# Layer 1 of a graph network: the difference as two accumulating products, the pair sum on VectorE

## The edit

The difference is no longer formed. The product with W_hp is made from the own rows, and a second product, of the sums with the negated W_hp, is accumulated on it in the same bank. The two identity products of the pair are gone; VectorE adds the two gated parts in SBUF, and its sum of the rest now reads that instead of a PSUM bank. The copy of the indices moves ahead of the twelve gate reductions. GpSimd takes the root of group g-2 ahead of the gathers of a turn, where it took that of g-1 behind them, and this instruction carries the gathers' wait, so that the small addition that did is gone.

```diff
--- before.py
+++ after.py
@@ -102,6 +102,7 @@
         wabs = sb("wabs", [P, D])
         wk = sb("wk", [P, 3, D])
         wk_in = sb("wk_in", [P, 3, D])
+        wh_neg = sb("wh_neg", [P, D])
         own2 = sb("own2", [P, P])
         bcol = sb("bcol", [P, 5])
 
@@ -227,7 +228,6 @@
         h1g = sb("h1g", [P, 2, TG, D])
         h2g = sb("h2g", [P, 2, TG, W])
         accg = sb("accg", [P, TG, D])
-        uT = sort_area[:, 1024:1536].rearrange("p (t n) -> p t n", t=TG)
         ay = sort_area[:, 4096:5632].rearrange("p (k t n) -> p k t n", t=TG, k=3)
         outg = sort_area[:, 5632:6656].rearrange("p (s t n) -> p s t n", s=2, t=TG)
         dot_junk = nat_area[:, 0:3 * TG * D // 2].bitcast(f16).rearrange("p (k t n) -> p k t n", k=3, t=TG)
@@ -367,7 +367,6 @@
         hT_sb = sem("l1_hT_copied")
         yT_ps = sem("l1_yT_ready")
         yT_sb = sem("l1_yT_copied")
-        u_rdy = sem("l1_uT_ready")
         xi_ps = sem("l1_own_products_ready")
         xl_ps = sem("l1_low_products_ready")
         xh_ps = sem("l1_high_products_ready")
@@ -753,9 +752,11 @@
                                                  in_=e_sum[:, 0:D], in_offset=None, bounds_check=last_row,
                                                  compute_op=ALU.add).then_inc(g_sct, 16)
                     pool.wait_ge(g_sct, 16 * k + (16 * NC + 16))
-            def l1_rstds(g, s):
+            def l1_rstds(g, s, indices=False):
                 if not (isinstance(g, int) and g < 2):
                     pool.wait_ge(out_rdy, g - 1)
+                if indices:
+                    pool.wait_ge(gidx1, g + 6)
                 pool.wait_ge(var1, g + 1)
                 nc.gpsimd.tensor_tensor(rstd_o[:, s], vare[:], minus_half[:], ALU.pow).then_inc(rstd1, 1)
 
@@ -763,10 +764,17 @@
                 gathers(g, g % 2, h1_d, P, TG, gat1, gidx1)
 
             def l1_step(g, s4):
-                if not (isinstance(g, int) and g + 3 >= NG):
-                    gathers(g + 3, 1 - s4 % 2, h1_d, P, TG, gat1, gidx1)
-                if not (isinstance(g, int) and g == 0):
-                    l1_rstds(g - 1, 1 - s4 % 2)
+                s = s4 % 2
+                more = not (isinstance(g, int) and g + 3 >= NG)
+                if not (isinstance(g, int) and g < 2):
+                    l1_rstds(g - 2, s, more)
+                if more:
+                    if isinstance(g, int):
+                        pool.wait_ge(gidx1, g + 4)
+                    for t in range(TG):
+                        nc.gpsimd.indirect_dma_start(out=gx[:, 1 - s, t, 0:D], out_offset=None, in_=h1_d,
+                                                     in_offset=bass.IndirectOffsetOnAxis(ap=gidx[:, 1 - s, t:t + 1], axis=0),
+                                                     bounds_check=last_node, oob_is_err=False).then_inc(gat1[1 - s], 16)
 
             for g in range(4):
                 l1_step(g, g)
@@ -775,6 +783,7 @@
                     l1_step(4 * i + s, s)
             for g in range(4 * ((NG - 3) // 4), NG):
                 l1_step(g, g % 4)
+            l1_rstds(NG - 2, 0)
             l1_rstds(NG - 1, 1)
 
 
@@ -1281,14 +1290,6 @@
                                                       accum_out=dots[:, k, t:t + 1])
                 last.then_inc(dots_rdy, 1)
 
-            def l1_high(g):
-
-                dve.wait_ge(hT_sb, g + 1)
-                dve.wait_ge(yT_sb, g + 1)
-                if not (isinstance(g, int) and g == 0):
-                    dve.wait_ge(xh_ps, g)
-                v.tensor_tensor(uT[:], xT[0], bank(0).rearrange("p (t n) -> p t n", t=TG), ALU.subtract).then_inc(u_rdy, 1)
-
             def l1_gate_scale(g):
                 dve.wait_ge(dots_rdy, g + 1)
                 v.tensor_tensor(gate_in[:, 0], dots[:], dinv[:, bass.ds(g * TG, TG)].unsqueeze(1).broadcast_to([P, 3, TG]),
@@ -1304,12 +1305,16 @@
                 dve.wait_ge(ay2_rdy, g + 1)
                 v.tensor_tensor(own_sum[:, s4 % 2], ay[:, 2], own_rows[s4][:, :, 0:D], ALU.add).then_inc(own_rdy, 1)
 
+            def l1_pair(g, s):
+                if not (isinstance(g, int) and g < 2):
+                    dve.wait_ge(out_rdy, g - 1)
+                dve.wait_ge(ay_rdy, g + 1)
+                v.tensor_tensor(total[s][:], ay[:, 0], ay[:, 1], ALU.add).then_inc(pair_rdy, 1)
+
             def l1_total(g, s):
                 dve.wait_ge(pair_rdy, g + 1)
                 dve.wait_ge(own_rdy, g + 1)
-                if not (isinstance(g, int) and g < 2):
-                    dve.wait_ge(out_rdy, g - 1)
-                v.tensor_tensor(total[s][:], bank(2 + 3 * s).rearrange("p (t n) -> p t n", t=TG), own_sum[:, s], ALU.add).then_inc(res_rdy, 1)
+                v.tensor_tensor(total[s][:], total[s][:], own_sum[:, s], ALU.add).then_inc(res_rdy, 1)
 
             def l1_stats(g, s):
                 dve.wait_ge(res_rdy, g + 1)
@@ -1340,17 +1345,16 @@
 
                 whole = isinstance(g, int)
                 s = s4 % 2
-                more = not (whole and g + 1 >= NG)
                 before_it = not (whole and g == 0)
-                l1_dots(g, s)
                 if not (whole and g + 3 >= NG):
                     l1_indices(g + 3, 1 - s)
+                l1_dots(g, s)
                 l1_gate_scale(g)
                 if before_it:
+                    l1_pair(g - 1, 1 - s)
+                l1_gate_bias(g)
+                if before_it:
                     l1_total(g - 1, 1 - s)
-                l1_gate_bias(g)
-                if more:
-                    l1_high(g + 1)
                 if not (whole and g < 2):
                     l1_shift(g - 2, s)
                 if not (whole and g + 2 >= NG):
@@ -1367,7 +1371,6 @@
             l1_onehots(0, 0)
             l1_onehots(1, 1)
             l1_indices(2, 0)
-            l1_high(0)
             for g in range(4):
                 l1_step(g, g)
             with dve.Fori(1, (NG - 3) // 4) as i:
@@ -1376,6 +1379,7 @@
             for g in range(4 * ((NG - 3) // 4), NG):
                 l1_step(g, g % 4)
             l1_shift(NG - 2, 0)
+            l1_pair(NG - 1, 1)
             l1_total(NG - 1, 1)
             l1_stats(NG - 1, 1)
             l1_means(NG - 1)
@@ -1712,7 +1716,6 @@
                 pe.wait_ge(gat1[s], landed(g, s, 16 * TG, half))
                 if not first:
                     pe.wait_ge(yT_sb, g)
-                    pe.wait_ge(u_rdy, g)
                 for t in range(TG):
                     o = bank(0)[:, t * P:(t + 1) * P]
                     mm(o, gx[:, s, t, :], oh[:, s, t, :], start=(t == 0), stop=True, skip_group_check=True)
@@ -1725,48 +1728,36 @@
                     last = mm(o, h1g[:, s, t, :], own2[:], start=False, stop=True, skip_group_check=True)
                 last.then_inc(yT_ps, 1)
 
-            def l1_product(g, s, k, src, done):
+            def l1_product(g, s, k, src, weight, done, start=True):
                 if not (isinstance(g, int) and g < 2):
                     pe.wait_ge(ay_rdy, g - 1)
                 for t in range(TG):
-                    last = mm(bank(2 + 3 * s + k)[:, t * P:(t + 1) * P], src[:, t, :], wk[:, k, :], start=(t == 0), stop=True,
+                    last = mm(bank(2 + 3 * s + k)[:, t * P:(t + 1) * P], src[:, t, :], weight, start=(start and t == 0), stop=True,
                               skip_group_check=True)
-                last.then_inc(done, 1)
-
-            def l1_early(g, s):
+                if done is not None:
+                    last.then_inc(done, 1)
+
+            def l1_products(g, s):
                 pe.wait_ge(hT_sb, g + 1)
-                l1_product(g, s, 2, xT[0], xi_ps)
+                l1_product(g, s, 0, xT[0], wk[:, 0, :], None)
+                l1_product(g, s, 2, xT[0], wk[:, 2, :], xi_ps)
                 pe.wait_ge(yT_sb, g + 1)
-                l1_product(g, s, 1, s1T[:], xl_ps)
-
-            def l1_pairs(g, s):
-                pe.wait_ge(ay_rdy, g + 1)
-                for k in range(2):
-                    last = mm(bank(2 + 3 * s), ident[:], ay[:, k].rearrange("p t n -> p (t n)"), start=(k == 0), stop=(k == 1))
-                last.then_inc(pair_rdy, 1)
-
-            def l1_high(g, s):
-                pe.wait_ge(u_rdy, g + 1)
-                if not (isinstance(g, int) and g < 2):
-                    pe.wait_ge(res_rdy, g - 1)
-                l1_product(g, s, 0, uT[:], xh_ps)
+                l1_product(g, s, 1, s1T[:], wk[:, 1, :], xl_ps)
+                l1_product(g, s, 0, s1T[:], wh_neg[:], xh_ps, start=False)
 
             def l1_step(g, s4, quarter, half, more=2):
                 s, ahead = s4 % 2, (s4 + 2) % 4
                 if more > 0:
-                    l1_early(g + 1, 1 - s)
-                    l1_high(g + 1, 1 - s)
+                    l1_products(g + 1, 1 - s)
                 if more > 1:
                     l1_transposes(g + 2, ahead, quarter)
                     l1_sums(g + 2, s, half)
-                l1_pairs(g, s)
 
             pe.wait_ge(own2_rdy, 1)
```

(8 more changed lines are left out.)

## The computation

```python
h_hp = x @ W_hp.T + b_hp
H_hp = relu(h_hp - agg(h_hp))
H_lp = relu(agg(x @ W_lp.T + b_lp))
H_i  = relu(x @ W_i.T + b_i)
a_h, a_l, a_i = sigmoid(H_hp @ wlin_h + blin_h), sigmoid(H_lp @ wlin_l + blin_l), sigmoid(H_i @ wlin_i + blin_i)
y = a_h[:, None] * H_hp + a_l[:, None] * H_lp + a_i[:, None] * H_i
x = layernorm(x + y)          # agg: weighted sum over the edges
```

## Baseline

| | |
|---|---|
| median of three runs | 1722.49 us |
| profiled execution | 1721.08 us, span 1719.3 us |
| PE busy | 1578.1 us (92%) |
| PE weight loads | 1303.1 us (76%) |
| DVE busy | 1530.9 us (89%) |
| ACT busy | 1170.5 us (68%) |
| POOL busy | 1238.7 us (72%) |

### Its profile

One profiled execution on the slowest core, in us unless ns is written; L12 is line 12 of the kernel. 1 busy time (PEld: TensorE's weight loads), 2 busy tenths in 40 slices (PEclk: granted clock), 3 DMA queues, 4 the chain that ended last, 5 costly groups with the idle time before them and its releaser, 6 DMA issues.

```text
span 1719.3 us, 48428 instructions
## 1 busy us (share of the span) xinstructions
PE 1578.1 (92%) x11098; PEld 1303.1 (76%) x11098; DVE 1530.9 (89%) x7638; ACT 1170.5 (68%) x3562; POOL 1238.7 (72%) x1432
## 2 busy tenths in 40 slices
PE   2659999869999999999999969999999999999996
PEld 1545555558999899998999858888888888888884
DVE  8879999869888888888888859999999999999997
ACT  1426767525666666666666648888888888888887
POOL 5008999966777777777777557888888888888873
PEclk8559999989999999999999979999999999999998
DMA  1000000047887888887888644444444444444442
GB/s 46 1 1 1 0 0 0 1 108 179 205 203 200 200 206 206 204 204 196 206 205 206 160 111 126 129 133 129 129 129 128 128 129 129 129 129 129 128 130 71
DMA packets 368589, 217.20 MB, mean 126 GB/s; under 512 B 31345, under 2 KB 348384, under 8 KB 368554
## 3 DMA queue, kind: packets, MB, share of 16 engines
q1 hardware_dynamic: 340967, 190.69, 43.7%
q0 software_dynamic: 26656, 25.81, 6.0%
q10 hardware_dynamic: 931, 0.30, 0.1%
HBM read 158.32 MB, written 77.27 MB: 137 GB/s over the span
## 4 chain that ended last, share of the span: by engine, by line
PE 48%; DVE 20%; POOL 12%; issue 10%; ACT 6%; DVEq 2%; DMA 1%; ACTq 0%; POOLq 0%; SPq 0%
PE psum L1645 9%; PE psum L1661 7%; DVE nat_area L1279 7%; POOL src_oh L665 6%; ACT sort_area L1978 5%; PE psum L1620 5%; PE psum L1732 4%; PE psum L1627 4%; POOL dinv L671 4%; PE psum L1633 3%; PE psum L1636 3%; DVE sort_area L1290 3%; PE psum L1725 3%; PE psum L1718 3%; DVE stats L1317 2%
## 5 line engine op out<-in xcount | busy, mean ns | idle before, releaser
L720 POOL DMA_INDIRECT gx<-h_scratch,gidx x392 | 438.6, 1119 | 118.4 <-issue 97.2
L720 POOL DMA_INDIRECT gx<-in_x,gidx x294 | 325.7, 1108 | 91.0 <-issue 58.6
L1967 ACT ACTIVATE sort_area<-psum,gates 128x128 f32<-128x128 f32 x1176 | 314.7, 400 | 3.2
L1279 DVE SCALAR_TENSOR_TENSOR nat_area<-psum,vec 128x128 f16<-128x128 f32 x1176 | 255.5, 285 | 0.3 <-PE psum L1732 0.3
L1645 PE MATMUL psum<-wz,xT 128*128 128x256 f32 x784 | 190.3, 386 | 3.9 <-DVE res L1147 2.1
L665 POOL TENSOR_SCALAR src_oh<-iota,sort_s 128x128 f16<-128x128 f32 x200 | 122.1, 618 | 99.4 <-ACT sort_s L1848 99.4
L1745 PE MATMUL psum<-sort_area,ident 128*128 128x512 f32 x392 | 186.5, 599 | 6.6 <-ACT sort_area L1967 6.6
L1881 ACT ACTIVATE p<-psum,rc 128x128 f32<-128x128 f32 x392 | 112.1, 369 | 92.7 <-PE psum L1661 92.7
L1661 PEld LDWEIGHTS psum<-s1T,oh 128*128 128x128 f32 (+1 forms) x1176 | 147.0, 192 | 25.1 <-issue 0.6
L1645 PEld LDWEIGHTS psum<-wz,xT 128*128 128x128 f32 x784 | 141.6, 191 | 19.9 <-issue 4.5
L1718 PE MATMUL psum<-oh,gx 128*128 128x128 f32 x784 | 152.7, 277 | 3.6 <-DMA gx<-h_scratch,gidx 3.6
(11 more groups left out here) (381 smaller groups left out, 4232.0 us busy)
## 6 DMA issues: line engine op xcount, KB each, us to landing
h_scratch<-h2g SPq DMA_DIRECT2D x97, 258.0 KB, 4.2
xg<-in_x SPq DMA_DIRECT2D x97, 256.0 KB
xT<-in_xT SPq DMA_DIRECT2D x97, 256.0 KB
h_scratch<-h1g SPq DMA_DIRECT2D x97, 256.0 KB, 3.6
h1g<-h_scratch SPq DMA_DIRECT2D x97, 256.0 KB
out<-sort_area SPq DMA_DIRECT2D x97, 256.0 KB, 2.2
h2g<-h_scratch SPq DMA_DIRECT2D x49, 258.0 KB
sort_area<-h_scratch SPq DMA_DIRECT2D x48, 258.0 KB
```

The lines of the kernel that those rows point to most:

```text
L720: nc.gpsimd.indirect_dma_start(out=gx[0:rows, s, t, :], out_offset=None, in_=table, in_offset=bass.IndirectOffsetOnAxis(ap=gidx[0:rows, s, ...
L1279: last = v.scalar_tensor_tensor(dot_junk[:, k, t, :], bank(2 + 3 * s + k)[:, t * P:(t + 1) * P], 0.0, vec[:, k * D:(k + 1) * D], ALU.max, ...
L1967: last = a.activation(ay[:, k, t, :], bank(2 + 3 * s + k)[:, t * P:(t + 1) * P], ACT.Relu, scale=gates[:, k, t:t + 1])
```

## On the chip

The edit cost 2.8% of the run time.

The changed kernel takes 1773.99 us (median of 4 runs, 1770.43 to 1778.32), the kernel before 1723.62 us beside it. The ratio is 1.0277, with a 95% interval of 1.0256 to 1.0299: about 50 us slower. The direction was forecast, the size was not: 1731 us was predicted, and 1745 us was the upper end of the range.

The account below looks back on a forecast made before the run. The circle through VectorE's index copy and TensorE's one-hot sums was to set the turn at 7.15 to 7.25 us, 0.05 to 0.15 longer; over about 95 turns 5 to 14 us, taken as 8.5, giving 1731 us, range 1716 to 1745.

Parts of the forecast that it names:

- The circle: VectorE's moved index copy waits for TensorE's one-hot sums, these for VectorE's one-hots; sums end about 0.1 us after VectorE wants to begin.
- what the copy itself adds: Time of the index copy at the head of VectorE's turn, said to add little, as does the wait for the pair.
- TensorE gets lighter: TensorE loses two identity products, 1.88 us, and gains one product, about 1.06 us: about 0.8 us less a turn.
- the lighter products win nothing: VectorE gains nothing: the subtraction that goes takes 0.68 us, the pair sum that comes is estimated at 0.68 us too.
- VectorE's own work still asks for about 7.1 us a turn: VectorE, 189.93 of 200 us busy, was said to need about 7.1 us a turn after the change as well.
- strongest way to the other side: TensorE's slack releases ScalarE and VectorE earlier, turn 0.1 us shorter, about 1712 us; chance of faster by over 0.2%: 0.24.

## Looking back

### Why the direction was right and the size was wrong

**The main cause is the place of the index copy.** With only this copy put back behind the twelve gate reductions, the changed kernel takes 1732.62 us in place of 1773.99. With the copy alone moved ahead in the kernel before, that kernel takes 1819.83 us in place of 1724.63. At the head of VectorE's turn the copy waits for the one-hot sums, which wait for the one-hots that VectorE makes later in its turn than the copy. The circle copy, one-hots, sums, copy takes 7.45 us in one turn and 7.76 or 7.88 us in the next, mean 7.65 us, against a turn of 7.11 us before. When the one-hots were made about 0.7 us earlier in the turn, and the copy was left at the head, the kernel took 1727.38 us: as long as the circle is longer than VectorE's own turn, its length sets the time.

**The circle was forecast; its size is the step that failed.** The prediction said that the moved copy closes this circle, let it be only 0.1 us longer than VectorE's turn, called what the copy itself adds little, and came to 8.5 us in all. About 50 us were measured. Its estimate corresponds to 5.09 us from the first reduction to the end of the one-hots, 0.06 us to the sums and 2.06 us of sums, 7.21 us together. Measured, from the first reduction to the end of the one-hots it was 4.96 us, and to this came four terms that were left out or too small:

- the copy itself, 0.18 us until the first reduction starts. It stands inside the circle, in front of everything;
- from the end of the sums to the copy, 0.16 us, which was not counted at all;
- from the end of the one-hots to the weight load of the sums 0.05 us in one turn and 0.31 us in the next, 0.18 us in the mean;
- the sums, 2.10 to 2.15 us when TensorE starts them after standing idle.

4.96 + 0.18 + 0.16 + 0.18 + 2.13 is 7.61 us, close to the mean turn of 7.65 us. Each term is small, but they are four times the 0.1 us that the circle was given above the turn, and about 95 turns pay them.

**That TensorE gets lighter was right; its size, about 0.8 us a turn, was too large.** TensorE's busy time is 193.81 of 200 us before, at 7.11 us a turn, so 6.89 us a turn. With only the products and the pair sum changed it is 182.67 of 200 us at 6.98 us a turn, so 6.37 us, and in the kernel as changed 166.32 of 200 us at 7.65 us, so 6.36 us. That is 0.5 us less. Where the other 0.3 us went was not taken apart.

**That the lighter products win nothing, because VectorE's own work still asks for about 7.1 us a turn, was wrong.** With only the products and the pair sum changed the kernel takes 1711.85 us (ratio 0.9925, interval 0.9897 to 0.9953), about 13 us less than the kernel before. VectorE's work did stay the same: the pair sum took 0.69 us, as wide as the subtraction that goes (0.68 us), and its busy time is 6.75 us a turn in both kernels (189.93 of 200 us at 7.11 us, 193.42 of 200 us at 6.98 us). What fell is its idle time, which had been read as work. In the kernel before, 0.14 us of this turn stood idle between the gate scaling, which ended at 1405.06, and the sum of the rest at 1405.20. The sum may only overwrite its buffer when ScalarE has made the normalised rows that were read from it, and these ended at 1405.08:

```profile
1403.44 1.64 ACT L1978 ACTIVATE sort_area<-hd,shift_o,rstd_o 128x128 f32<-128x128 f32 x4
...
1404.89 0.17 DVE L1294 TENSOR_TENSOR gate_in<-dots,dinv 128x12 f32<-128x12 f32 x1
...
1405.20 0.69 DVE L1312 TENSOR_TENSOR hd<-psum,xg 128x512 f32<-128x512 f32 x1
```

VectorE's idle time ahead of this sum is 4.2 us in 42 turns between 1200 and 1500 us, 0.10 us a turn, most of the 0.13 us that the turn falls by. With the products and the pair sum alone, the pair sum carries this wait. There ScalarE's rows ended at 1452.49, 0.18 us ahead of the pair sum at 1452.67, and the idle time ahead of it is 0.1 us in 36 turns between 1250 and 1500 us.

**The prediction's strongest way to the other side was that the lighter TensorE releases ScalarE and VectorE earlier, so that the turn falls by 0.1 us and the time to about 1712 us.** This is what the kernel does once the copy and GpSimd's order are put back: the turn falls by 0.13 us and the time to 1711.85 us. It was tied to sums that are always done in time. As the change stands this does not hold, since the copy waited for the sums in all 13 turns between 1400 and 1500 us.

**GpSimd's new order had no term in the sum, and costs nothing in the kernel as changed.** With its old order and the copy at the head the kernel takes 1773.11 us. In the kernel as changed GpSimd stood waiting for the indices 1.1 to 1.5 us in each turn, and its root was finished about 3 us ahead of the shift that needs it. The order does cost 20.8 us once the copy is behind the reductions (1732.62 against 1711.85 us). The trace shows where most of it goes: the root then begins at about the same time as VectorE's pair sum, lasts up to 1.58 in place of 1.04 us, and the shift waits for it in 43 of 84 turns. So the parts do not add up: the circle costs 61 us without GpSimd's new order (1773.11 against 1711.85), and 41 us with it.

What stays open is why the sums start 0.31 us after the one-hots in every second turn and 0.05 us in the others. The trace names no releaser for the later weight load. The same alternation is there with the copy put back and with the products alone, and no run aimed at it. Open as well is what holds the kernel with the earlier one-hots 15.5 us above 1711.85 us.

### What to carry to other kernels

Before an instruction moves ahead within an engine's turn, follow what it waits for, and ask whether that hangs on something that the same engine makes later in the turn. If it does, add up the whole circle, with the instruction itself and the hand-over between engines at each crossing (0.05 to 0.31 us here), and compare the sum with the turn; a margin of 0.1 us is none. Idle time on the busiest engine is no work, so ask also what each of its gaps waits for. A change of several parts should be timed in parts: here one part won 13 us, one lost 41 to 61 us, and one cost nothing or 21 us depending on where another stood.

### What the hardware showed that was not expected

With only the index copy put back behind the reductions, GpSimd's power of 128x4 values took 1.03 us when it began 0.09 us ahead of VectorE's addition of two 128x512 SBUF operands, and 1.58 us when it began 0.02 us behind it; the addition took 0.69 us in both cases. With only the products and the pair sum changed it ran beside the gate reductions, which read PSUM and one SBUF operand, and took 1.04 to 1.06 us in all 86 instances between 1050 and 1650 us. The Trainium skill, "SBUF — State Buffer", section "Who interferes with whom", says that a VectorE instruction with two SBUF inputs contends with a GpSimd instruction that reads SBUF, and that the order of issue decides who is held up. The trace agrees for GpSimd, which took 0.55 us more when it came second. It shows no such delay for VectorE: its addition took 0.69 us also when it was the one that came second.

From the first weight load to the end of the last product, TensorE's eight pairs of sums took 2.06 us behind other products and 2.10 to 2.15 us after about 1 us of idling, at the same granted clock of 1.00; their first pair (two one-hot passes) lasted 0.46 to 0.49 us in place of 0.39 us.
